# An attention walk with its fill work spread over the steps, three slots for h, and the first h loaded ahead of the tables

## The chip, the cores and the metric

One core of a Trainium2 chip runs the whole program. The metric is the device time of one execution in microseconds (us). A matmul runs on TensorE (PE; PEld is its weight load), elementwise work on VectorE (DVE), ScalarE (ACT) and GpSimd (POOL). SyncE (SP) and ScalarE issue the transfers (DMA).

## The reference

The layer takes 16 batches of 256 tokens with 512 features. Cut to what matters:

```python
h = tok(x, log_dt, log_w_real, w_imag)                # (16, 256, 512): the token mixer
q = (ln(h) @ Wq).reshape(16, 256, 16, 32 + 64)        # 16 heads: 32 plain columns, 64 rotary
c_kv = ln(h) @ Wdkv                                   # 128 latent columns
k_nope, v = split((c_kv @ Wukv).reshape(16, 256, 16, 64))
k_rope = rope(ln(h) @ Wkr)                            # one for all heads
scores = (q_nope k_nope + rope(q_rope) k_rope) / sqrt(96), causal
h = h + (softmax(scores) @ v).reshape(16, 256, 512) @ Wo
h = h + gelu(ln(h) @ proj1.T + b1) @ proj2.T + b2     # hidden width 2048
```

All is float32. `ln` is a normalisation over the features without weights.

## The kernel before

Three parts run one after the other: `token_mixer`, `attention` and `feed_forward`. The change lies in `attention` alone.

**Batches and stages.** Attention works through 16 batches. The work on a batch is cut into stages, and one list, `ORDER`, says in which order all five engines meet them. Each engine's program goes down the same list, takes the stages in which it has a part, and waits on semaphores for the others' parts. No engine reorders anything. `walk` (L653) first runs the stages of batch 0 that stand in the list as work on a next batch, then the whole list 15 times, then the part that belongs to batch 15 itself.

**Steps.** `attention_order` builds the list from steps. With heads counted from 0, step s holds the softmax sum's reciprocal and the scaling of head s-3 (`REC`), the scores of head s-1 (`S`), the exponential of head s-2 (`EXP`), then what `FILL[s]` names, then every fourth step the product with v (`PV`), and the transposes of the probabilities of head s-6 (`PT`). There are 23 steps to a batch; steps 23, 24 and 25 are steps 0, 1 and 2 of the next batch. Scores run in steps 1 to 16, exponentials in 2 to 17, `PT` in 6 to 21.

**Fill stages.** An entry (stage, 1, n) works on the next batch, (stage, 0, n) on the present one.

- `LOAD` brings h in (ScalarE issues it); `LNS` is its statistics on VectorE (L840 to L846), `LNR` a first guess of the reciprocal root on ScalarE (L757, L759), `LNN` five small Newton operations on VectorE (L852 to L860) and the normalisation on GpSimd (L706). `LN2S`, `LN2R` and `LN2N` do the same to h after attention.
- `XT` and `X2T` transpose the normalised h, four transposes each (L987). For `XT`, ScalarE makes a rounded high part (L782) and VectorE the remainder (L890); `X2T` is copied by ScalarE (L808).
- `QR` (four, rotary columns of four heads each) and `QN` (two) are 24 products of 256 columns each, `CKV` and `KR` 12 each, `KN` six. `V` is three products of 512 columns, `WO` twelve (each of these in three terms, L943 to L945).
- After a `QR`, VectorE rotates (L871, L872), GpSimd adds (L712), and SyncE issues eight transfers into `q_t` (L675), after a `QN` another eight (L682). `KRX` is GpSimd's broadcast of the rotary key into `k_t` (L738).
- After `WO`, VectorE adds h (L912); SyncE stores the sum in `LN2S` (L687) and the transposed result after `X2T` (L692).

**What limits the running ahead.** TensorE issues the scores of head n only when VectorE has reduced head n-2 (two banks of PSUM; the wait in L1022, the reduction in L919). The fill products share two banks, `shared`, in turn; each use waits until the readers of the use before the last have finished. `PV` of four heads waits until all four transposed blocks are copied (L820 on ScalarE for the heads in `PT_ACT`, L928 on VectorE for the others: 3, 5, 6, 7, 10 and 11). The scores of heads 0, 4, 8 and 12 wait for all eight transfers of their `QR`, and h has two slots.

**The beginning.** ScalarE issues ten transfers of tables (L745 to L750), waits for them (L752), and then issues the load of h of batch 0. VectorE and TensorE also start with a wait for the tables (L830, L938).

Of the kernel before, what the change touches and what calls it, by code (L numbers as in the profile page):

```python
# [33 lines left out]
KD = DIM // P  # L34
# [54 lines left out]
def token_mixer(nc, c_parts, log_dt, log_w_real, w_imag, weights, whi, wlo, ident, mixed):  # L89
# [465 lines left out]
FIRST = [(stage, 0, n) for stage, ahead, n in ORDER if ahead == 1]  # L555
LAST = [s for s in ORDER if s[1] == 0]
# [3 lines left out]
def attention(nc, mixed, whi, wlo, ident, rope_tok, rope_feat, causal, h2_dram, x2_dram):  # L560

    with ExitStack() as ctx:
# [14 lines left out]
        h_sb = sb("h_sb", [P, 2, TT, DIM])  # L577
# [32 lines left out]
        h_in = [sem(f"h_in{i}") for i in range(2)]  # L610
# [4 lines left out]
        gates = {e: sem(f"gate_{e}") for e in ("sp", "pool", "dve")}  # L615
# [11 lines left out]
        q_rope_in = [sem(f"q_rope_in{g}") for g in range(4)]  # L627
# [4 lines left out]
        def at(b, per, n):  # L632

            return b[0] * (2 * per) + (b[1] * per + n)

        def wait(eng, s, b, per, n):
            value = at(b, per, n)
            if not isinstance(value, int) or value > 0:
                eng.wait_ge(s, value)
# [6 lines left out]
        LAST_USES = {stage: (ahead, n) for stage, ahead, n in  # L646
                     [s for s in ORDER if s[0] in SHARED][-2:] + [(s, 1, n) for s, _, n in FIRST if s in SHARED][-2:]}

        def gate(eng, name):

            eng.sem_inc(gates[name], 1)

        def walk(eng, stages):  # L653

            stages(FIRST, (0, 0), True)
            for n in range(BATCH - 1):
                stages(ORDER, (0, n), False)
            stages(LAST, (0, BATCH - 1), False)
# [3 lines left out]
        @block.sync  # L662
        def _(sp):
            def rows(b, t):
                return bass.ds(b[0] * (2 * SEQ) + (b[1] * SEQ + t * P), P)

            def stages(order, base, first):
                for stage, ahead, n in order:
                    b = (base[0], base[1] + ahead)
                    if stage == "QR":  # L670
                        wait(sp, q_rope_ready, b, 4, n + 1)
                        wait(sp, done["S"], b, HEADS, 4 * n + 4 - HEADS)
                        for j in range(4):
                            for i in range(2):
                                sp.dma_start(q_t[32 * i:32 * i + 32, 4 * n + j, :],  # L675
                                             q_cos[32 * j:32 * j + 32, n % 2, i, :]).then_inc(q_rope_in[n], 16)
                    if stage == "QN":
                        wait(sp, q_nope_ready, b, 2, n + 1)
                        wait(sp, done["S"], b, HEADS, 8 * n + 8 - HEADS)
                        for i in range(2):  # L680
                            for j in range(4):
                                sp.dma_start(q_t[ROPE:DQK, 8 * n + 4 * i + j, :],  # L682
                                             q_nope[32 * j:32 * j + 32, n, i, :]).then_inc(q_nope_in[n], 16)
                    if stage == "LN2S":
                        wait(sp, h2_ready, b, 2, 2)
                        gate(sp, "sp")
                        sp.dma_start(h2_dram[bass.ds(b[0] * (2 * SEQ) + b[1] * SEQ, SEQ), :].rearrange("(t q) d -> q t d", q=P),  # L687
                                     h_sb[:, b[1] % 2]).then_inc(h2_stored, 16)
                    if stage == "X2T" and n == 1:
                        wait(sp, x2_ready, b, 2, 2)  # L690
                        gate(sp, "sp")
                        sp.dma_start(x2_dram[:, :, bass.ds(b[0] * (2 * SEQ) + b[1] * SEQ, SEQ)], x2_t[:]).then_inc(x2_stored, 16)  # L692

            walk(sp, stages)
            sp.wait_ge(h2_stored, 16 * BATCH)
            sp.wait_ge(x2_stored, 16 * BATCH)

        @block.gpsimd
        def _(pool):
            def normalise(j, b):  # L700

                wait(pool, newton[j], b, 5, 5)
                wait(pool, done["XT" if j == 0 else "X2T"], b, 2, 0)
                gate(pool, "pool")
                for t in range(TT):
                    pool.tensor_scalar(xn[j][:, t, :], h_sb[:, b[1] % 2, t, :], lnt[j][:, 4, t:t + 1],  # L706
                                       lnt[j][:, 5, t:t + 1], ALU.mult, ALU.add).then_inc(xn_ready[j], 1)
# [6 lines left out]
            def stages(order, base, first):  # L714
                for stage, ahead, n in order:
                    b = (base[0], base[1] + ahead)
                    if stage == "LNN":
                        normalise(0, b)
                    if stage == "LN2N":
                        normalise(1, b)  # L720
                    if stage == "QR":
                        add_rope(b, n)
                    if stage == "REC":

                        wait(pool, recip_ready, b, HEADS, n + 1)
                        gate(pool, "pool")
                        for t, cols in enumerate((slice(0, P), slice(P, 3 * P))):
                            ins = pool.tensor_scalar(probs[:, n % RING, cols], probs[:, n % RING, cols],  # L728
                                                     recips[:, n, t:t + 1], 1.0, ALU.mult, ALU.mult)
                        ins.then_inc(norm_ready, 1)  # L730
                    if stage == "KRX":

                        wait(pool, kr_read, b, 1, 1)
                        pool.tensor_tensor(kr_s[:], kr_a[:], kr_b[:], ALU.add).then_inc(kr_sum, 1)
                        wait(pool, kr_sum, b, 1, 1)
                        wait(pool, done["S"], b, HEADS, 0)
                        gate(pool, "pool")
                        pool.tensor_scalar(k_t[0:ROPE, :, :], kr_s[:].unsqueeze(1).to_broadcast([ROPE, HEADS, SEQ]),  # L738
                                           1.0, 0.0, ALU.mult, ALU.add).then_inc(kr_ready, 1)

            walk(pool, stages)

        @block.scalar
        def _(act):
            act.dma_start(mask[:], causal).then_inc(tables_in, 16)  # L745
            act.dma_start(cos_sin_t[:], rope_feat).then_inc(tables_in, 16)
            for j in range(4):
                rows = slice(32 * j, 32 * j + 32)
                act.dma_start(cos_q[rows, :], rope_feat[0:32, :]).then_inc(tables_in, 16)
                act.dma_start(sin_q[rows, :, :], rope_feat[ROPE:P, :].rearrange("(i f) s -> f i s", i=2)).then_inc(tables_in, 16)  # L750
            act.preload_act_table_set("natural_log_exp_and_others")
            act.wait_ge(tables_in, 160)  # L752
# [8 lines left out]
            def stages(order, base, first):  # L761
                use = 0
                for stage, ahead, n in order:
                    b = (base[0], base[1] + ahead)
                    half = b[1] % 2
                    ps = shared[use % 2]
                    use += stage in SHARED
                    if stage == "LOAD":
                        wait(act, h2_stored, b, 16, -16)
                        wait(act, xn_ready[1], b, 2, -2)  # L770
                        for t in range(TT):
                            src = mixed.rearrange("(t c a) h l -> t c h a l", t=TT, a=NA)[t, b[1]]
                            act.dma_start(h_sb[:, b[1] % 2, t, :].rearrange("q (a l) -> q a l", a=NA), src
                                          ).then_inc(h_in[b[1] % 2], 16)
                    if stage == "LNR":
                        guess(0, b)
                    if stage == "LN2R":
                        guess(1, b)
                    if stage == "XT":
# [9 lines left out]
                    if stage == "QN":  # L789
                        wait(act, done["QN"], b, 2, n + 1)  # L790
                        if b[1]:
                            act.wait_ge(q_nope_in[n], 128 * b[1])
# [500 lines left out]
```

## Time and profile before

| | us |
|---|---|
| three runs, median | 1818.61 (1816.27 to 1818.83) |
| the profiled execution | 1817.95 |
| its span, first to last instruction | 1816.2 |
| TensorE busy in the span | 1656.9 (91%) |
| VectorE, ScalarE, GpSimd busy | 790.3, 757.3, 662.0 |

The span is what the rows of the trace cover; the execution's own time has 1.75 us around it. A busy TensorE is not an engine at its peak: a matmul's record covers its way through the pipeline, so that in a packed stretch the records overlap. The distance between the starts of two matmuls is what one of them costs there. Attention takes the stretch from about 179 to 1085 us.

### The profile page before, as it was taken

Reading aid. Unit: us, or ns where it says so; the run is one execution under the profiler, and the core shown is the slowest. Engines: PE = TensorE matmul, PEld = TensorE weight load, DVE = VectorE, ACT = ScalarE, POOL = GpSimd, SP = SyncE. Lnnn points to the kernel's source line nnn. Section 1 sums busy time; section 2 is a strip of 40 time slices with the busy share of each in tenths; the row PEclk is TensorE's granted clock in tenths of the full one; section 3 lists DMA queues with packets and bytes.
Section 4 is the critical chain, followed back from the end, with each engine's and each line's share of the span. In section 5 each row is a group of like instructions: output and inputs, shape, how many; then the busy total and the mean of one; then the engine's idle time right before and its main releaser. Section 6 shows DMA issues by size and latency. Waiting matters only on the chain. (4 is left out here: it accounts for less than half of the span.)

```text
span 1816.2 us, 33017 instructions
## 1 busy us (share of the span) xinstructions
PE 1656.9 (91%) x11552; PEld 1408.4 (78%) x11552; DVE 790.3 (44%) x2378; ACT 757.3 (42%) x2054; POOL 662.0 (36%) x895
## 2 busy tenths in 40 slices
PE   1888699999999999999999959999999999999998
PEld 1888678778888778888778847888888888888887
DVE  8995356655556655556655543111111121111111
ACT  5761254554555554555554543232232323232321
POOL 2884244444454444445444439620201011111110
PEclk9999799999999999999999988999999999999999
DMA  1352112222122222122222124210101020101000
GB/s 52 118 157 86 44 45 61 63 67 66 40 58 61 64 66 67 40 59 61 63 65 68 39 63 153 92 69 0 69 0 69 0 69 0 69 3 66 15 31 23
DMA packets 101410, 104.69 MB, mean 58 GB/s; under 512 B 17056, under 2 KB 75296, under 8 KB 101280
## 3 DMA queue, kind: packets, MB, share of 16 engines
q1 hardware_dynamic: 81856, 88.15, 15.7%
q10 hardware_dynamic: 19424, 14.88, 2.8%
q8 instruction: 72, 1.18, 0.3%
q14 instruction: 58, 0.48, 0.1%
HBM read 44.24 MB, written 33.55 MB: 43 GB/s over the span
## 5 line engine op out<-in xcount | busy, mean ns | idle before, releaser
L1182 DVE TENSOR_TENSOR g_lo<-g_raw,g_hi 128x512 fp32r<-128x512 f32 x128 | 98.8, 772 | 547.2 <-ACT g_hi L1174 547.2
L1171 ACT ACTIVATE g_raw<-up_bank,b 128x512 f32<-128x512 f32 x128 | 88.1, 688 | 500.6 <-PE up_bank L1202 500.6
L943 PE MATMUL shared<-xt_hi,whi 128*128 128x256 f32 x896 | 265.7, 297 | 2.2 <-DVE xt_lo L890 1.5
L814 ACT ACTIVATE probs<-probs,neg_max 128x128 f32<-128x128 f32 (+1 forms) x512 | 227.4, 446 | 88.2 <-DVE neg_max L919 85.5
L728 POOL TENSOR_SCALAR probs<-probs,recips 128x128 f32<-128x128 f32 (+1 forms) x512 | 209.3, 424 | 133.2 <-DVE recips L924 133.2
L945 PE MATMUL shared<-xt_hi,wlo 128*128 128x256 f32 x896 | 250.1, 279 | 0.0
L944 PE MATMUL shared<-xt_lo,whi 128*128 128x256 f32 x896 | 249.9, 279 | 0.0
L1200 PE MATMUL up_bank<-x_hi,up_hi 128*128 128x512 f32 x512 | 203.6, 398 | 12.4 <-POOL up_lo L1151 11.6
L1201 PE MATMUL up_bank<-x_lo,up_hi 128*128 128x512 f32 x512 | 203.1, 397 | 0.0
L1213 PE MATMUL out_bank<-down_lo,g_hi 128*128 128x512 f32 x512 | 202.4, 395 | 0.0
L1214 PE MATMUL out_bank<-down_hi,g_lo 128*128 128x512 f32 x512 | 202.3, 395 | 0.0
L1202 PE MATMUL up_bank<-x_hi,up_lo 128*128 128x512 f32 x512 | 202.1, 395 | 0.0
L1212 PE MATMUL out_bank<-down_hi,g_hi 128*128 128x512 f32 x512 | 201.9, 394 | 0.0
L1135 POOL TENSOR_TENSOR x_lo<-x_raw,x_hi 128x512 fp32r<-128x512 f32 x28 | 35.3, 1298 | 423.4 <-ACT x_hi L1166 423.4
L943 PEld LDWEIGHTS shared<-xt_hi,whi 128*128 128x128 f32 x896 | 169.1, 189 | 11.1 <-ACT x_t L808 6.5
L919 DVE CUSTOM_DVE_ANT_0 probs<-s_bank,mask 128x128 f32<-128x128 f32 (+1 forms) x512 | 160.6, 351 | 33.8 <-PE s_bank L1025 32.2
L499 PE MATMUL ypsum<-vt,wts 128*64 128x128 f32 x2048 | 119.1, 280 | 56.6 <-DVE wts L457 46.0
L944 PEld LDWEIGHTS shared<-xt_lo,whi 128*128 128x128 f32 x896 | 169.5, 189 | 1.2
L945 PEld LDWEIGHTS shared<-xt_hi,wlo 128*128 128x128 f32 x896 | 169.2, 189 | 0.0
L499 PEld LDWEIGHTS ypsum<-vt,wts 128*64 128x64 f32 x2048 | 117.0, 142 | 58.6 <-DVE wts L457 49.7
L1025 PE MATMUL s_bank<-k_t,q_t 96*128 96x256 f32 x512 | 153.7, 382 | 0.0
L712 POOL TENSOR_TENSOR q_cos<-q_cos,q_sin 128x512 f32<-128x512 f32 x64 | 82.1, 1283 | 140.0 <-DVE q_sin L872 140.0
(164 smaller groups left out, 3096.3 us busy)
## 6 DMA issues: line engine op xcount, KB each, us to landing
q_t<-q_cos SPq DMA_DIRECT2D x512, 32.0 KB, 1.9
mixed<-ystage SPq DMA_DIRECT2D x32, 256.0 KB, 2.3
h_sb<-mixed ACTq DMA_DIRECT2D x32, 256.0 KB, 3.3
q_t<-q_nope SPq DMA_DIRECT2D x256, 32.0 KB, 1.9
h_dram<-h_sb SPq DMA_DIRECT2D x16, 512.0 KB, 2.8
x_dram<-x_t SPq DMA_DIRECT2D x16, 512.0 KB, 3.4
x_raw<-x_dram SPq DMA_DIRECT2D x32, 256.0 KB, 5.7
res<-h_dram SPq DMA_DIRECT2D x8, 1024.0 KB, 5.6
```

The lines of the kernel that those rows point to most:

```text
L499: last = pe.matmul(ypsum[p][rows, e, :], wts[:, b, (r * TT + t) * HE + he, :], v[:, b, t * HE + he, :], start=s == 0 and r == 0, stop=s == ...
L728: ins = pool.tensor_scalar(probs[:, n % RING, cols], probs[:, n % RING, cols], recips[:, n, t:t + 1], 1.0, ALU.mult, ALU.mult)
L814: ins = act.activation(probs[:, n % RING, cols], probs[:, n % RING, cols], ACT.Exp, bias=neg_max[:, n, t:t + 1], scale=-1.0, accum_out=sum ...
L943: pe.matmul(out, lh, rh, start=n == 0, stop=False)
L944: pe.matmul(out, lh, rl, start=False, stop=False)
L945: last = pe.matmul(out, ll, rh, start=False, stop=n == len(pairs) - 1)
L1200: pe.matmul(up_bank[m % 2][:], up_hi[:, m, k, :], x_hi[:, k, :], start=k == 0, stop=False)
L1201: pe.matmul(up_bank[m % 2][:], up_hi[:, m, k, :], x_lo[:, k, :], start=False, stop=False)
L1202: last = pe.matmul(up_bank[m % 2][:], up_lo[:, m, k, :], x_hi[:, k, :], start=False, stop=k == KD - 1)
L1212: pe.matmul(out_bank[t][:], g_hi[:, m % G, rows], down_hi[:, m, :], start=m == 0, stop=False)
L1213: pe.matmul(out_bank[t][:], g_hi[:, m % G, rows], down_lo[:, m, :], start=False, stop=False)
L1214: last = pe.matmul(out_bank[t][:], g_lo[:, m % G, rows], down_hi[:, m, :], start=False, stop=m == NM - 1)
```

## The change

- `FILL` is laid out anew. The output product, the second normalisation and its transposes of a batch (`WO`, `LN2S`, `LN2R`, `LN2N`, `X2T`) are no longer done at the end of their own batch, but in steps 3 to 12 of the next one (ahead = -1). `QR`, `QN` and `WO` are cut into two halves, written `"QR/"` and `"QR"`, that stand in different steps; both halves write one bank, and the readers come after the second. `QR` 3 moves from step 4 to steps 7 and 8, `KRX` from 21 to 18.
- `h_sb` has three slots, since h of a batch is now needed until step 8 of the next one.
- `q_rope_in` has one semaphore to a head instead of one to four heads, and each head's scores wait for their own two transfers. The scores of head 0 wait for the first `KN` alone, those of head 8 for the second.
- `walk` becomes the generator `batches`, which runs the list for n = -1 to 16 and leaves out stages whose batch does not exist. The `sem_inc` on `gates` are gone.
- SyncE issues the load of h of batch 0 first and the ten tables behind it. Of the engines only VectorE waits for the tables, ahead of its `KR`, `QR` and `S` stages of batch 0.

```diff
-EARLY = 4
+EARLY = 3
 FILL = {
-    4: [("LOAD", 1, 0), ("QR", 0, 3)],
-    6: [("LNS", 1, 0)],
-    7: [("LNR", 1, 0)],
-    8: [("LNN", 1, 0)],
-    10: [("XT", 1, 0)],
-    11: [("XT", 1, 1)],
-    13: [("QR", 1, 0)],
-    14: [("CKV", 1, 0), ("KR", 1, 0)],
-    16: [("QN", 1, 0)],
-    17: [("QR", 1, 1)],
-    18: [("QN", 1, 1)],
-    20: [("V", 1, 0)],
-    21: [("KRX", 1, 0)],
-    22: [("KN", 1, 0), ("V", 1, 1)],
-    STEPS: [("KN", 1, 1), ("WO", 0, 0), ("WO", 0, 1), ("LN2S", 0, 0)],
-    STEPS + 1: [("LN2R", 0, 0), ("LN2N", 0, 0)],
-    STEPS + 2: [("QR", 1, 2)],
-    STEPS + 3: [("X2T", 0, 0), ("X2T", 0, 1)],
+    3: [("LOAD", 1, 0), ("WO/", -1, 0)],
+    4: [("WO", -1, 0)],
+    5: [("WO/", -1, 1), ("LNS", 1, 0)],
+    6: [("WO", -1, 1), ("LN2S", -1, 0), ("LNR", 1, 0)],
+    7: [("QR/", 0, 3), ("LNN", 1, 0), ("LN2R", -1, 0)],
+    8: [("QR", 0, 3), ("LN2N", -1, 0)],
+    9: [("XT", 1, 0)],
+    10: [("XT", 1, 1)],
+    11: [("X2T", -1, 0)],
+    12: [("X2T", -1, 1)],
+    13: [("QR/", 1, 0)],
+    15: [("QR", 1, 0)],
+    16: [("CKV", 1, 0)],
+    17: [("KR", 1, 0)],
+    18: [("QN/", 1, 0), ("KRX", 1, 0)],
+    19: [("QN", 1, 0), ("V", 1, 0)],
+    20: [("KN", 1, 0), ("QN/", 1, 1)],
+    21: [("QN", 1, 1), ("V", 1, 1)],
+    22: [("QR/", 1, 1)],
+    STEPS: [("QR", 1, 1), ("KN", 1, 1)],
+    STEPS + 1: [("QR/", 1, 2)],
+    STEPS + 2: [("QR", 1, 2)],
 }
...
-        h_sb = sb("h_sb", [P, 2, TT, DIM])
+        h_sb = sb("h_sb", [P, 3, TT, DIM])
...
+        def batches():
+            for n in range(-1, BATCH + 1):
+                use = 0
+                for stage, ahead, part in ORDER:
+                    if 0 <= n + ahead < BATCH:
+                        yield stage, n + ahead, part, use % 2
+                    use += stage in SHARED
...
         def _(sp):
+            for t in range(TT):
+                sp.dma_start(h_sb[:, 0, t, :].rearrange("q (a l) -> q a l", a=NA),
+                             mixed.rearrange("(t c a) h l -> t c h a l", t=TT, a=NA)[t, 0]).then_inc(h_in[0], 16)
+            sp.dma_start(cos_sin_t[:], rope_feat).then_inc(tables_in, 16)
...
         def _(act):
-            act.wait_ge(tables_in, 160)
...
+                if stage == "LOAD" and b > 0:
+                    wait(act, h2_stored, b, 16, -32)
+                    wait(act, xn_ready[1], b, 2, -4)
...
         def _(dve):
-            dve.wait_ge(tables_in, 160)
...
+                for j in range(4):
+                    if n >= 2:
+                        dve.wait_ge(q_rope_in[4 * n - 8 + j], 32 * (b + 1))
+                    elif b:
+                        dve.wait_ge(q_rope_in[4 * n + 8 + j], 32 * b)
...
+                if b == 0 and stage in ("KR", "QR", "S"):
+                    dve.wait_ge(tables_in, 160)
...
         def _(pe):
-            pe.wait_ge(tables_in, 160)
...
+                if whole == "WO":
+                    wait(pe, o_lo_ready, b, 4, 4)
+                    for i in halves(stage):
+                        last = three(ps[:], [((o_hi[:, g, tile], o_lo[:, g, tile]), weight(WO + g * DIM, DIM))
+                                             for g in range(2 * i, 2 * i + 2)], first=i == 0, final=i == 1)
+                if stage == "S":
+                    if n == 0:
+                        wait(pe, kr_ready, b, 1, 1)
+                    pe.wait_ge(q_rope_in[n], 32 * (b + 1))
+                    if n % 8 == 0:
+                        wait(pe, kn_act, b, 2, n // 8 + 1)
+                        wait(pe, kn_dve, b, 2, n // 8 + 1)
+                        pe.wait_ge(q_nope_in[n // 8], 128 * (b + 1))
```

## Rows read from the trace of the kernel before

**Rows 1.** The page: the span of the profiled execution.
```profile
span 1816.2 us, 33017 instructions
```

**Rows 2.** TensorE's waits, whole span: us in total, times, longest.
```profile
PE shared L987 <- POOL xn L706: 47.4, 32, 17.5
PE s_bank L1024 <- DVE neg_max L919: 20.9, 31, 1.7
```

**Rows 3.** Three stretches: us; busy PE, PEld, DVE, ACT, POOL; TensorE clock; DMA.
```profile
218.90:274.60 55.70, 52.41 (x394) 45.35 (x395) 29.09 (x118) 27.15 (x91) 23.97 (x40) 0.94 0.18 46
274.60:1034.70 760.10, 710.88 (x5630) 618.75 (x5629) 449.17 (x1806) 399.41 (x1330) 356.65 (x588) 1.00 0.21 59
1034.70:1093.10 58.40, 35.84 (x266) 28.32 (x264) 27.07 (x119) 26.97 (x91) 20.98 (x41) 0.87 0.25 81
```

**Rows 4.** TensorE in time, batch 4: start us, us, what, idle before and releaser.
```profile
452.38 0.49 PE L1033 MATMUL pt_bank<-ident,probs 128*128 128x128 f32 x3
453.82 0.46 PE L1024 MATMUL s_bank<-k_t,q_t 96*128 96x128 f32 x2 [0.95 <-DVE neg_max L919]
...
460.45 0.49 PE L1033 MATMUL pt_bank<-ident,probs 128*128 128x128 f32 x3
460.78 0.39 PE L1024 MATMUL s_bank<-k_t,q_t 96*128 96x128 f32 x2
...
461.28 0.44 PE L943 MATMUL shared<-xt_hi,whi 128*128 128x256 f32 x1
...
464.17 0.49 PE L1033 MATMUL pt_bank<-ident,probs 128*128 128x128 f32 x3
...
486.40 0.47 PE L943 MATMUL shared<-whi,o_hi 128*128 128x512 f32 x1 [0.26 <-DVE o_lo L931]
...
492.00 0.38 PE L1024 MATMUL s_bank<-k_t,q_t 96*128 96x128 f32 x2
```

**Rows 5.** VectorE in time, batch 4.
```profile
451.11 1.28 DVE L840 BATCH_NORM_STATS2 stats<-h_sb 128x6 f32<-128x512 f32 x2
...
452.91 0.16 DVE L924 RECIPROCAL recips<-sums 128x2 f32<-128x2 f32 x1
...
453.59 0.16 DVE L924 RECIPROCAL recips<-sums 128x2 f32<-128x2 f32 x1
...
454.21 0.23 DVE L852 TENSOR_TENSOR lnt<-lnt 128x2 f32<-128x2 f32 x1
454.48 0.42 DVE L854 TENSOR_TENSOR lnt<-lnt 128x2 f32<-128x2 f32 x1
...
455.41 0.16 DVE L924 RECIPROCAL recips<-sums 128x2 f32<-128x2 f32 x1
...
464.37 0.69 DVE L871 TENSOR_TENSOR q_cos<-shared,cos_q 128x512 f32<-128x512 f32 x1 [1.07 <-PE shared L945]
...
465.57 0.55 DVE L928 COPY probs_t<-pt_bank 128x384 f32<-128x384 f32 x1
```

**Rows 6.** Line L854 on VectorE, all batches: duration min, median, max.
```profile
L854 DVE TENSOR_TENSOR lnt<-lnt x32: 160/163/421, 191.4 to 1077.7; 128x2 f32<-128x2 f32 x32
```

**Rows 7.** SyncE's issues after a QN; then median us from issue to landing.
```profile
474.44 4.95 SPq L682 DMA_DIRECT2D q_t<-q_nope  x8
...
q_t<-q_cos SPq DMA_DIRECT2D x512, 32.0 KB, 1.9
...
x_raw<-x_dram SPq DMA_DIRECT2D x32, 256.0 KB, 5.7
```

**Rows 8.** Attention's beginning: ScalarE's issues, SyncE's first QN issues, VectorE.
```profile
178.92 0.33 ACTq L745 DMA_DIRECT2D mask<-causal  x1
...
185.03 0.96 ACTq L773 DMA_DIRECT2D h_sb<-mixed  x2
...
210.43 5.03 SPq L682 DMA_DIRECT2D q_t<-q_nope  x8
...
188.78 1.29 DVE L840 BATCH_NORM_STATS2 stats<-h_sb 128x6 f32<-128x512 f32 x2 [22.45 <-DMA h_sb<-mixed]
```

More of the change, by code:

```diff
@@ L554 @@
 ORDER = attention_order(FILL)
-FIRST = [(stage, 0, n) for stage, ahead, n in ORDER if ahead == 1]
-LAST = [s for s in ORDER if s[1] == 0]
 SHARED = ("XT", "CKV", "KR", "QN", "QR", "KN", "V", "WO", "X2T")
@@ L609, in attention @@
         tables_in = sem("tables_in")
-        h_in = [sem(f"h_in{i}") for i in range(2)]
+        h_in = [sem(f"h_in{i}") for i in range(3)]
         stat_done, var_ready, guess_ready, newton, xn_ready = (
@@ L614, in attention @@
             for n in ("stat_done", "var_ready", "guess_ready", "newton", "xn_ready"))
-        gates = {e: sem(f"gate_{e}") for e in ("sp", "pool", "dve")}
         done = {k: sem(f"done_{k}") for k in SHARED + ("S", "PT", "PV")}
@@ L626, in attention @@
                   "o_hi_ready", "o_lo_ready"))
-        q_rope_in = [sem(f"q_rope_in{g}") for g in range(4)]
+        q_rope_in = [sem(f"q_rope_in{h}") for h in range(HEADS)]
         q_nope_in = [sem(f"q_nope_in{i}") for i in range(2)]
@@ L632, in at @@
         def at(b, per, n):
-            return b[0] * (2 * per) + (b[1] * per + n)
+            return b * per + n
         def wait(eng, s, b, per, n):
             value = at(b, per, n)
-            if not isinstance(value, int) or value > 0:
+            if value > 0:
                 eng.wait_ge(s, value)
@@ L644, in attention @@
                  "KN": [(kn_act, 2), (kn_dve, 2)], "V": [(v_ready, 2)], "WO": [(h2_ready, 2)], "X2T": [(x2_ready, 2)]}
[L646 to L658, printed above, removed]
+        def batches():
[5 more added lines that the diff above has]
+                    use += stage in SHARED
         block = ctx.enter_context(nc.Block())
@@ L663, in _ @@
         def _(sp):
[L664 to L672, printed above, removed]
-                        for j in range(4):
[L674 to L692, printed above, removed]
@@ L694, in _ @@
-            walk(sp, stages)
+            for t in range(TT):
[3 more added lines that the diff above has]
+            for j in range(4):
+                rows = slice(32 * j, 32 * j + 32)
+                sp.dma_start(cos_q[rows, :], rope_feat[0:32, :]).then_inc(tables_in, 16)
+                sp.dma_start(sin_q[rows, :, :], rope_feat[ROPE:P, :].rearrange("(i f) s -> f i s", i=2)).then_inc(tables_in, 16)
@@ new lines, in _ @@
+            sp.dma_start(mask[:], causal).then_inc(tables_in, 16)
+            for stage, b, n, bank_use in batches():
+                if stage == "QR":
+                    wait(sp, q_rope_ready, b, 4, n + 1)
+                    wait(sp, done["S"], b, HEADS, 4 * n + 4 - HEADS)
+                    for j in range(4):
+                        for i in range(2):
+                            sp.dma_start(q_t[32 * i:32 * i + 32, 4 * n + j, :],
+                                         q_cos[32 * j:32 * j + 32, n % 2, i, :]).then_inc(q_rope_in[4 * n + j], 16)
+                if stage == "QN":
+                    wait(sp, q_nope_ready, b, 2, n + 1)
+                    wait(sp, done["S"], b, HEADS, 8 * n + 8 - HEADS)
+                    for i in range(2):
+                        for j in range(4):
+                            sp.dma_start(q_t[ROPE:DQK, 8 * n + 4 * i + j, :],
+                                         q_nope[32 * j:32 * j + 32, n, i, :]).then_inc(q_nope_in[n], 16)
+                if stage == "LN2S":
+                    wait(sp, h2_ready, b, 2, 2)
+                    sp.dma_start(h2_dram[bass.ds(b * SEQ, SEQ), :].rearrange("(t q) d -> q t d", q=P),
+                                 h_sb[:, b % 3]).then_inc(h2_stored, 16)
+                if stage == "X2T" and n == 1:
+                    wait(sp, x2_ready, b, 2, 2)
+                    sp.dma_start(x2_dram[:, :, bass.ds(b * SEQ, SEQ)], x2_t[:]).then_inc(x2_stored, 16)
@@ L712, in add_rope @@
                 pool.tensor_tensor(q_cos[:, n % 2], q_cos[:, n % 2], q_sin[:, n % 2], ALU.add).then_inc(q_rope_ready, 1)
[L714 to L739, printed above, removed]
@@ L741, in _ @@
-            walk(pool, stages)
+            for stage, b, n, bank_use in batches():
+                if stage == "LNN":
+                    normalise(0, b)
+                if stage == "LN2N":
+                    normalise(1, b)
+                if stage == "QR":
+                    add_rope(b, n)
+                if stage == "REC":
+                    wait(pool, recip_ready, b, HEADS, n + 1)
+                    for t, cols in enumerate((slice(0, P), slice(P, 3 * P))):
+                        ins = pool.tensor_scalar(probs[:, n % RING, cols], probs[:, n % RING, cols],
+                                                 recips[:, n, t:t + 1], 1.0, ALU.mult, ALU.mult)
+                    ins.then_inc(norm_ready, 1)
+                if stage == "KRX":
+                    wait(pool, kr_read, b, 1, 1)
+                    pool.tensor_tensor(kr_s[:], kr_a[:], kr_b[:], ALU.add).then_inc(kr_sum, 1)
+                    wait(pool, kr_sum, b, 1, 1)
+                    wait(pool, done["S"], b, HEADS, 0)
+                    pool.tensor_scalar(k_t[0:ROPE, :, :], kr_s[:].unsqueeze(1).to_broadcast([ROPE, HEADS, SEQ]),
+                                       1.0, 0.0, ALU.mult, ALU.add).then_inc(kr_ready, 1)
@@ L743, in _ @@
         @block.scalar
         def _(act):
[L745 to L750, printed above, removed]
             act.preload_act_table_set("natural_log_exp_and_others")
-            act.wait_ge(tables_in, 160)
@@ L828, in _ @@
         @block.vector
         def _(dve):
-            dve.wait_ge(tables_in, 160)
             def statistics(j, b):
-                h = h_sb[:, b[1] % 2]
+                h = h_sb[:, b % 3]
                 wait(dve, xn_ready[j], b, 2, 0)
                 if j == 0:
-                    dve.wait_ge(h_in[b[1] % 2], b[0] * 32 + (b[1] // 2 * 32 + 32))
+                    dve.wait_ge(h_in[b % 3], b // 3 * 32 + 32)
                 else:
@@ L866, in rotate @@
                 wait(dve, done["QR"], b, 4, n + 1)
-                if n >= 2:
-                    dve.wait_ge(q_rope_in[n - 2], 128 * (b[1] + 1))
-                elif b[1]:
-                    dve.wait_ge(q_rope_in[n + 2], 128 * b[1])
+                for j in range(4):
+                    if n >= 2:
+                        dve.wait_ge(q_rope_in[4 * n - 8 + j], 32 * (b + 1))
+                    elif b:
+                        dve.wait_ge(q_rope_in[4 * n + 8 + j], 32 * b)
                 dve.tensor_tensor(q_cos[:, n % 2], x, cos_q[:].unsqueeze(1).to_broadcast([P, 2, SEQ]), ALU.mult)
@@ L936, in _, with three @@
         @block.tensor
         def _(pe):
-            pe.wait_ge(tables_in, 160)
-            def three(out, pairs, width=None):
+            def three(out, pairs, first=True, final=True):
                 for n, ((lh, ll), (rh, rl)) in enumerate(pairs):
-                    pe.matmul(out, lh, rh, start=n == 0, stop=False)
+                    pe.matmul(out, lh, rh, start=first and n == 0, stop=False)
                     pe.matmul(out, lh, rl, start=False, stop=False)
-                    last = pe.matmul(out, ll, rh, start=False, stop=n == len(pairs) - 1)
+                    last = pe.matmul(out, ll, rh, start=False, stop=final and n == len(pairs) - 1)
@@ L946, in three, with halves @@
                 return last
+            def halves(stage):
+                return (0,) if stage.endswith("/") else (1,)
             def weight(col, width):
```

380 lines of the change are left out of this document (172 added, 208 removed).

## The prediction

> **What bounds the kernel now.** I read the page first, then TensorE's waits, then stretches of attention, then single batches in time on each engine. The page says that the profiled execution's span is 1816.2 us [rows 1], with 91% of it under a TensorE record. The waits say which engine TensorE stands for: in 31 of its waits for the normalised h it loses 47.4 − 17.5 = 29.9 us, in one 17.5 us at attention's beginning, and 20.9 us in 31 waits for the score reduction [rows 2].
>
> The stretches are cut where TensorE starts the scores of head 0. From batch 1's to batch 15's it takes 760.1 us [rows 3], that is 14 periods of 54.3 us, at full clock. In one period VectorE is busy 449.17 / 14 = 32.1 us, ScalarE 28.5, GpSimd 25.5: none is full, and TensorE is the only engine that could bound a period. But it does not run packed. Steps 7 to 9 have no fill product, and there TensorE runs into the other engines. A packed transpose group to the next scores is 460.78 − 460.45 = 0.33 us; the same pair with a wait in it is 453.82 − 452.38 = 1.44 us, so the 0.95 us gap costs 1.1 us [rows 4], since the packed matmuls' overlap is lost too. Two more such places (the first `XT` and the first `X2T`, which wait for GpSimd's h) cost 1.1 to 1.2 us each by the same subtraction, and six small ones between 0.3 and 0.6 us (the wait ahead of `WO`, 0.26 us of gap, is one [rows 4]) 2.4 us together. So 3.4 + 2.4 = 5.8 us of each period are waits, and 48.5 us are TensorE's own work.
>
> **The change part by part.** I count from profile times and correct to the runs' median at the end.
>
> *TensorE's work* stays: the same 402 matmul records in a batch. Halving `QR`, `QN` and `WO` puts eight more boundaries between products into a period. A score group ahead of a product costs 461.28 − 460.78 = 0.50 us, no more than ahead of a transpose, so I take them at nothing; at most they cost 8 × 0.05 us. Nine more waits on `q_rope_in` in a batch lie on TensorE's sequencer, behind running matmuls: nothing.
>
> *The steps as laid out.* A whole `QR` is 464.17 − 461.28 = 2.9 us, half 1.4; a `WO` is (492.00 − 486.40) / 2 = 2.8 us, half 1.4 [rows 4]. Scores with packed transposes are about 0.9, `XT` or `X2T` 0.55, a `PV` 0.8. With step 1 at 0, step 3 begins at 4.0, step 6 at 9.9, 7 at 12.2, 8 at 14.5, 9 at 16.8, 10 at 18.3. There is a fill product in each step from 3 to 25 but 14. The old stalls of steps 7 to 9 go if the other engines keep up with this.
>
> *The two normalisations* now overlap. VectorE's costs back to back: statistics 452.91 − 451.11 = 1.8 us, reciprocal and score reduction 454.21 − 453.59 = 0.6, Newton 455.41 − 454.21 = 1.2, a rotation 465.57 − 464.37 = 1.2, a copy 0.5 [rows 5]; an addition of h or a remainder of `XT` is one 512-wide operation, 0.6. The new queue: `LNS` in step 5 ends at 11.0, the reduction of head 5 at 11.6, the second `WO` addition 12.0 to 12.6, `LN2S` to 14.6, head 6 at 15.2, `LNN` at 16.3, head 7 at 16.9, the rotation of `QR` 3 at 18.1, `LN2N` 19.1, head 8 at 19.7, `XT` remainder 20.3, copy of head 3's transposes 20.8. TensorE wants them as follows. Head 8's scores at 16.8 need head 6 (15.2): in time. Head 9's at 18.3 need head 7 (16.9): in time. The first `XT` at 17.4 needs the first half of h, 16.3 + 0.8: in time, just. `PV` 0 at 19.4 needs the copy at 20.8 and begins at 20.9: **a new stall of 1.5 us**. What stood late in the old layout (h for `XT`, reductions) is early; what is late next is this copy, queued behind VectorE's normalisations. After it VectorE has room: steps 11 to 14 give it 1.1 us each.
>
> *ScalarE* has 0.9 us for an exponential pair and 0.5 to 0.6 for a copy; steps 9 to 12 ask 1.5 to 2.4 us of it against TensorE's 1.45 to 2.3, and TensorE's stall gives it the rest. 0.0 to 0.7 us; I take 0 within the stall.
>
> *Banks.* `QR` 2 begins 1.25 us after `QR` 1 ended in the same bank, and the rotation needs 1.2 us and some 0.3 for semaphores and pipeline: 0.3 us. `PV` 1 stands right behind the copy of head 7: 0.2 us. Period: 48.5 + 1.5 + 0.3 + 0.2 = **50.5 us**.
>
> *Transfers.* SyncE's queue now has `QR` 0, `QN` 0, `QN` 1, `QR` 1, `QR` 2, h store, `QR` 3, x store. Eight issues take 4.95 us, a landing 1.9 us [rows 7]. `QN` 0 lands 2.1 us before head 0's scores; behind it `QN` 1's eight end at 1.2, so `QR` 1 is issued from 2.0 and head 4 lands at 5.2, for 7.9. `QR` 3, moved four steps later, is rotated at 18.1, added by GpSimd (which first ends head 5's scaling) at 20.0, and head 12 lands at 23.2; its scores come at about 26. All covered, by 2 to 3 us, thanks to a wait per head. With the old wait for all eight head 4 would stand at 8.9 and lose 1 us. h's own load (step 3) has two steps, some 4 us, as long as its landing took at the beginning (188.78 − 185.03 = 3.75 us [rows 8]).
>
> *The beginning.* h was issued at 185.03; now it is the first issue, where the mask's was, at 178.92: **6.1 us** earlier, and the chain to the first `XT` moves with it. The tables land some 5 us behind and are needed by the first rotation, 12 us later. The time from the first `XT` to head 0's scores was 25.7 us. In the new order those scores wait for the first `KN` only, but for `QN` 0's transfers: 210.43 + 5.03 + 1.9 = 217.4 against 218.9 [rows 3, 8]: **1.5 us**.
>
> *Batch 0.* It took 55.7 us from scores to scores, at a mean clock of 0.94 [rows 3]. It has no `WO` and `X2T` of a batch before it now: 50.5 − 5.6 − 1.1 − 1.5 (no `LN2S`, no stall) = 42.3 us; TensorE then runs thin in steps 3 to 6 and 11 to 12 and is held by ScalarE and by head 4's transfer, 2 us. 44.2 against 55.7: **11.5 us**. If the clock falls again as it did in that stretch, 3 us less.
>
> *Batch 15* pays that work back in its own steps 3 to 12. Old `PV` 0 began 17.8 us after head 0's scores; new 20.1 by the queue above without the first normalisation, and the `X2T` copies add 1 us: **−3.3 us**. The tail from the last `WO`, and feed_forward, stay.
>
> Sum: 14 × (54.3 − 50.5) = 53.2, + 6.1 + 1.5 + 11.5 − 3.3 = 69.0 us. The execution of 1817.95 us becomes 1749; the median of the runs lies 0.7 above it, so 1750.
>
> *A rule against the change.* Line L854 reads two tiny SBUF tensors, takes 0.16 us as a rule and up to 0.42 [rows 6], and the 0.42 of batch 4 fell beside a GpSimd scaling [rows 5]. The Trainium skill, "GPSIMD Engine Reference", section 1 (Specifications), has GpSimd share its SBUF interfaces with VectorE, with contention where VectorE reads two SBUF inputs. By that rule the trace agrees. The new layout puts more of VectorE's Newton operations beside GpSimd; that is the second rival.
>
> **The rivals.**
>
> 1. *All stalls go* (chance 0.20). VectorE's queue is shorter than I count, since its additions start early; period 48.5 to 49.5. With 48.5: 69.0 + 14 × 2.0 = 97 us, 1721. For it: every bound but one above is met. Against: head 3's copy is 1.5 us late by VectorE's own rows.
>
> 2. *VectorE's queue in steps 5 to 9 is later still* (0.26). Eight Newton operations with two SBUF inputs at 0.42 instead of 0.16 us give 2.1 us more ahead of `PV` 0; period 52.6, gain 15.8 + 14 × 1.7 = 39.6, so 1778. For it: the 0.42 us row. Against: 0.163 is the median.
>
> 3. *The change's outer parts only* (0.03): new waits as large as the old ones, period 54.3: 1818 − 15.8 = 1802.
>
> 4. *Slower: rope and plain-query transfers land late* (0.04). h's store, x's store, h's load and `QR` 3 now fall into ten steps. Once a landing takes 1.9 + x us, head 0, head 4 and head 12 each wait in every batch, 3x − 8.4 in all (slacks 2.1, 2.8, 3.5). It decides when this passes 3.8 + 15.8 / 14 = 4.9 us, at a landing of 6.4 us; at 7 us it is 6.9 us, the period 57.4 and the time 1817.95 − 15.8 + 14 × 3.1 = 1846. For it: with full queues a landing of 5.7 us is on record [rows 7]. Against: those were 256 KB each; the median of these is 1.9, and the DMA share in attention is 0.21 [rows 3].
>
> **How the numbers follow.** The forecast (period 49.5 to 51.5, 1736 to 1764) has 0.44; 0.03 is left for what I do not see, a third of it on the far side. Faster by over 0.2% (about what a measurement of this kernel can tell from no change): 0.44 + 0.20 + 0.26 + 0.03 + 0.01 = 0.94; slower 0.05; same 0.01. The range goes from rival 1's value, 1722, to 1785, past rival 2's 1778 for one more contended operation or two in each batch.
>
> **What would show it.** In the profile after: starts of head 0's scores 50.5 us apart; no wait of TensorE for h (L706's successor) after the first; a wait ahead of `PV` 0, ended by VectorE's copy of transposes, about 1.5 us once a batch; the first `XT` near 187; the first h statistics near 182.7. Wrong would be: waits for `q_t` transfers on the scores, waits for reductions in steps 7 to 9 as before, or a batch of more than 52.6 us.

## The result and the profile after

| | before | after |
|---|---|---|
| median of the runs, us | 1817.44 (1815.15 to 1818.83) | 1791.28 (1789.97 to 1795.12) |
| profiled execution, its span | 1817.95, 1816.2 | 1789.97, 1788.2 |
| TensorE, VectorE busy in the span | 1656.9, 790.3 | 1654.3, 812.5 |

The ratio is 0.9864 (95% interval 0.9845 to 0.9884): 1.4% faster. Forecast was 1750, with a range of 1722 to 1785. The direction was right; the gain is 26 us where 69 were forecast, and the time lies outside the range.

The page after, its span and the clock granted to TensorE in 40 slices (tenths):

```profile
span 1788.2 us, 32933 instructions
...
PEclk9999799999999999999999979999999999999999
```

TensorE's waits after (us in total, times, longest) answer to [rows 2]:

```profile
PE pv_bank L1011 <- issue: 39.1, 18, 2.8
PE shared L955 <- POOL xn L702: 16.2, 2, 11.1
...
PE s_bank L993 <- DMA q_t<-q_cos: 2.5, 1, 2.5
```

The waits for the normalised h fell from 32 to 2, and those for score reductions are gone. In their place stands a wait ahead of `PV` in each batch, for which the view names no releaser. Within the 14 periods it is 34.7 us in 14 waits.

The stretches after, cut at the first `XT` and at head 0's scores of batches 0, 1 and 15 (us; busy by engine; TensorE's clock; DMA), answer to [rows 3]:

```profile
185.40:208.50 23.10, 21.30 (x146) 19.56 (x147) 6.14 (x11) 5.32 (x10) 6.39 (x4) 0.86 0.10 24
208.50:257.90 49.40, 46.15 (x370) 41.76 (x371) 28.12 (x117) 27.29 (x91) 24.00 (x40) 0.93 0.19 47
257.90:1004.50 746.60, 711.09 (x5631) 638.94 (x5630) 469.67 (x1807) 403.85 (x1330) 357.08 (x588) 0.98 0.21 61
```

The 14 periods take 746.6 us for 760.1, that is 53.3 us for 54.3; 50.5 were forecast. VectorE is busy 20.5 us longer for the same operations, of which 15.5 us are the small Newton operations of the normalisations, and the clock's mean fell from 1.00 to 0.98. Batch 4 in time on TensorE, and then on VectorE and GpSimd (start us, us, what, idle before):

```profile
438.31 0.49 PE L1002 MATMUL pt_bank<-ident,probs 128*128 128x128 f32 x3
...
439.29 0.60 PE L955 MATMUL shared<-ident,xn 128*128 128x128 f32 x4
442.35 0.86 PE L1011 MATMUL pv_bank<-probs_t,v_sb 128*32 128x256 f32 x16 [2.45 <-issue]
```

```profile
438.50 0.42 DVE L831 TENSOR_TENSOR lnt<-lnt 128x2 f32<-128x2 f32 x1
438.95 1.22 DVE L833 TENSOR_SCALAR lnt<-lnt 128x2 f32<-128x2 f32 x1
...
441.09 0.69 DVE L866 TENSOR_TENSOR xt_lo<-shared,xt_hi 128x512 fp32r<-128x512 f32 x1
441.70 0.55 DVE L903 COPY probs_t<-pt_bank 128x384 f32<-128x384 f32 x1
...
438.88 1.27 POOL L708 TENSOR_TENSOR q_cos<-q_cos,q_sin 128x512 f32<-128x512 f32 x1
```

The transposes of head 3 end at 438.8, their copy on VectorE begins at 441.70, and `PV` 0 follows it at 442.35. In front of the copy stands the Newton chain of the second normalisation. One of its operations, on two numbers per partition, takes 1.22 us, from 438.95 to 440.17; GpSimd's rotary addition runs from 438.88 to 440.15. The operation ends when the addition does. From batch 1 on it is so in each batch: one Newton operation of 1.21 to 1.26 us under the addition of `QR` 3, beside a usual 0.17. Not every small operation is held: the reciprocal below, on as many numbers, ran in the midst of such an addition in its usual time, and so did the other 15 reciprocals that fell under one (0.158 to 0.163 us).

```profile
425.55 1.28 POOL L708 TENSOR_TENSOR q_cos<-q_cos,q_sin 128x512 f32<-128x512 f32 x1 [3.79 <-DVE q_sin L850]
...
426.00 0.16 DVE L899 RECIPROCAL recips<-sums 128x2 f32<-128x2 f32 x1
```

Last, two stretches at the same wait in batch 1 (same columns as above), the wait and what follows it:

```profile
278.00:281.00 3.00, 0.63 (x7) 0.30 (x9) 2.93 (x14) 1.46 (x5) 2.47 (x5) 0.95 0.12 30
281.00:284.00 3.00, 3.00 (x23) 2.17 (x16) 1.29 (x5) 1.34 (x6) 1.86 (x5) 0.50 0.21 52
```

After a stretch with 0.63 us of TensorE's work in three, the clock is at half, 1.2 GHz, while there is work to do. In the 14 periods it fell nine times; periods with a fall take 53.8 to 54.3 us, those without 52.2 to 52.4.

### The profile page after: what moved, and what is told of

Read it like the earlier page. It is cut to its first block and busy times, and to the rows that moved or that the text cites. A ratio compares the mean times of both kernels' runs of the same rounds, so it can differ in the third digit from the quotient of the medians.

```text
span 1788.2 us, 32933 instructions
## 1 busy us (share of the span) xinstructions
PE 1654.3 (93%) x11552; PEld 1431.1 (80%) x11552; DVE 812.5 (45%) x2378; ACT 761.9 (43%) x2054; POOL 661.1 (37%) x895
## 5 line engine op out<-in xcount | busy, mean ns | idle before, releaser
L916 PE MATMUL shared<-xt_hi,whi 128*128 128x256 f32 x896 | 278.8, 311 | 1.8 <-DVE xt_lo L866 1.5
L499 PE MATMUL ypsum<-vt,wts 128*64 128x128 f32 x2048 | 121.0, 283 | 53.3 <-DVE wts L457 44.9
L994 PE MATMUL s_bank<-k_t,q_t 96*128 96x256 f32 x512 | 159.9, 395 | 0.0
```

The lines of the kernel that those rows point to most:

```text
L499: last = pe.matmul(ypsum[p][rows, e, :], wts[:, b, (r * TT + t) * HE + he, :], v[:, b, t * HE + he, :], start=s == 0 and r == 0, stop=s == ...
L916: pe.matmul(out, lh, rh, start=first and n == 0, stop=False)
```

## The experiments

Medians are from four runs each; ratios are to the kernel before on the same chip. Periods are the mean of 14 from head 0's scores of batch 1 to those of batch 15 in the profiled execution.

**e1.** Who copies head 3's transposes.

```diff
-PT_ACT = (0, 1, 2, 4, 8, 9, 12, 13, 14, 15)
+PT_ACT = (0, 1, 2, 3, 4, 8, 12, 13, 14, 15)
```

> Head 3's transposes are copied by ScalarE instead of VectorE, head 9's the other way round; all else as in the changed kernel. Theory A (the wait ahead of PV 0 is VectorE's queue, and the clock falls follow from that wait): the 2.5 us gap ahead of PV 0 shrinks to under 0.3 us, at most 0.5 us comes back as a wait of head 10's scores for the reduction of head 8, no clock fall is left in the periods, a period goes from 53.3 to about 50.1 us, the whole from 1790 to about 1744. Rival B (the clock falls come from the layout, whatever the wait): the gap goes, the falls stay, period 51.2, about 1759. Rival C (VectorE's lateness only moves on): the gap goes and head 10's scores wait 2 us instead, time within 10 us of the changed kernel.

Measured: 1750.55 us, ratio 0.9637 (0.9618 to 0.9655); period 50.5 us, no clock fall in the 14 periods. Its stretch from batch 1 to batch 15, and what is left of waits:

```profile
257.40:964.10 706.70, 702.60 (x5631) 625.57 (x5630) 462.94 (x1807) 397.06 (x1330) 357.21 (x588) 1.00 0.23 64
```

```profile
PE s_bank L993 <- DVE neg_max L894: 3.1, 14, 0.6
...
PE pv_bank L1011 <- issue: 1.4, 2, 1.0
```

One exchange in a tuple is worth 41 us. Theory A holds in kind: the 39.1 us ahead of `PV` are 1.4, 3.1 us come back, nearly all ahead of head 10's scores, and the falls are gone with the wait. The period is 0.4 us longer than it said, the time 7 us.

**e2.** The second Newton chain ahead of the rotation.

```diff
-    8: [("QR", 0, 3), ("LN2N", -1, 0)],
+    8: [("LN2N", -1, 0), ("QR", 0, 3)],
```

> In step 8, LN2N stands ahead of QR 3, so that the second Newton chain runs before the rotation and no longer beside GpSimd's rotary addition. Theory A (one Newton operation is held for the whole of that addition, 1.22 instead of 0.17 us): no Newton operation over 0.45 us is left, the gap ahead of PV 0 goes from 2.5 to about 1.4 us, as the prediction had it; period down by 1.1 us, and by 2.2 if the clock falls go with it: 1757 to 1774. Rival D (VectorE is late for its own work, the addition only coincides): the gap stays at 2.3 to 2.5 us and the time within 3 us of the changed kernel.

Measured: 1780.05 us, ratio 0.9802 (0.9784 to 0.9821). A miss in size: period 52.4 us, five clock falls for nine. The chain now runs beside GpSimd's normalisation and its scaling of probabilities, and four of its five operations are still lengthened, each by less:

```profile
433.73 0.49 DVE L833 TENSOR_SCALAR lnt<-lnt 128x2 f32<-128x2 f32 x1
434.26 0.30 DVE L835 TENSOR_TENSOR lnt<-lnt 128x2 f32<-128x2 f32 x1
434.59 0.42 DVE L837 SCALAR_TENSOR_TENSOR lnt<-meanvar,lnt 128x2 f32<-128x2 f32 x1
```

The gap ahead of `PV` 0 went to 1.07 us, but 0.75 us (mean) appeared ahead of the second `XT`, whose bank waits for the rotation that is now later. Periods without a fall take 51.8 us, only 0.4 less. The 1.22 us operation is gone with the addition out of its way, but the whole chain takes 1.89 us (433.12 to 435.01) for 2.27 before: shorter holds by other GpSimd operations took the place of the long one. So the edit took 0.4 us off the chain and 0.4 us off the period, and it does not show what the period would be without any hold.

**e3.** Work for TensorE in the wait.

```diff
+        pad_bank = bank("pad_bank", [P, SEQ])
...
                 if stage == "PV":
+                    if n == 0:
+                        for k in range(16):
+                            pe.matmul(pad_bank[:], whi[:, WUK:WUK + P], whi[:, WUV:WUV + SEQ], start=k == 0, stop=k == 15)
```

> Added work whose result nobody reads: 16 products of 256 columns into a bank of their own, between the second XT and PV 0, some 1.9 us that lie inside the 2.7 us wait. Theory A (the clock falls come from TensorE standing in that wait): PV 0 begins at the same distance as before, the clock falls go, every period is 52.2 us instead of a mean of 53.3, time down by 12 to 17 us. Rival B: the falls stay and the time is the same or up to 5 us more.

Measured: 1779.44 us, ratio 0.9795 (0.9776 to 0.9814), 12 us faster than the changed kernel with 256 more products in the program. The same stretch, and the place in batch 4:

```profile
259.80:991.40 731.60, 722.73 (x5854) 653.74 (x5853) 469.66 (x1807) 401.88 (x1330) 357.04 (x588) 1.00 0.22 62
```

```profile
436.49 2.15 PE L1007 MATMUL pad_bank<-whi 128*128 128x256 f32 x16
439.18 0.86 PE L1015 MATMUL pv_bank<-probs_t,v_sb 128*32 128x256 f32 x16 [0.54 <-issue]
```

The mean period is 52.3 us, the clock 1.00 in all 14. `PV` 0 still begins 3.05 us behind the second `XT` (436.13 to 439.18), so only TensorE's standing idle is gone. The falls follow from that idleness and cost 53.33 − 52.26 = 1.07 us in the mean period.

**e4.** e1 and e2 together.

> e1 and e2 together. Theory A: the reductions of heads 7 and 8 come 1.1 us earlier than in e1, head 10's scores wait for nothing; period 49.6 us, about 1737. Rival C: as e1, nothing gained by the second edit.

Measured: 1753.60 us, ratio 0.9657 (0.9638 to 0.9676), period 50.7 us. No gain on e1 (0.2% the other way, within the intervals), as rival C had it: the wait ahead of head 10's scores is gone, and one of 0.73 us ahead of the second `XT` is there, as in e2. The chain, 1.9 us here, only moved from behind the rotation to ahead of it.

**e5.** The changed kernel with the layout of before, otherwise as it is (halves stand next to each other).

```diff
-EARLY = 3
+EARLY = 4
 FILL = {
+    4: [("LOAD", 1, 0), ("QR/", 0, 3), ("QR", 0, 3)],
...
+    STEPS: [("KN", 1, 1), ("WO/", 0, 0), ("WO", 0, 0), ("WO/", 0, 1), ("WO", 0, 1), ("LN2S", 0, 0)],
+    STEPS + 1: [("LN2R", 0, 0), ("LN2N", 0, 0)],
+    STEPS + 2: [("QR/", 1, 2), ("QR", 1, 2)],
+    STEPS + 3: [("X2T", 0, 0), ("X2T", 0, 1)],
 }
```

> The changed kernel with the layout of before (halves next to each other, output product and second normalisation at the end of their own batch, QR 3 in step 4, KRX in 21, EARLY 4); the early h, one semaphore per head, three slots and the code's new form stay. Theory A (outside the beginning the change is the layout): periods of 54.3 us as before, time of before less 6 to 9 us: 1806 to 1809. Rival E (the per-head waits or the dropped semaphore increments shorten the periods by themselves): periods under 53.8 us, time under 1800.

Measured: 1792.65 us, ratio 0.9879 (0.9863 to 0.9896), as fast as the changed kernel within the intervals. Theory A falls: on top of the rest, the layout that gives the change its name brought nothing measurable; the rest of the edit alone reaches the whole gain.

```profile
211.10:262.70 51.60, 49.28 (x393) 43.69 (x394) 29.94 (x120) 27.98 (x93) 23.96 (x40) 1.00 0.20 51
262.70:1011.20 748.50, 708.99 (x5629) 622.12 (x5628) 446.93 (x1806) 398.15 (x1330) 356.36 (x588) 1.00 0.21 60
```

Its periods are 53.5 us, 0.8 under before; within the 14 periods the waits for h are 15.2 us for 23.4 before. Batch 0 keeps its clock and takes 51.6 us for 55.7. Whether the old layout would gain from e1's copy as well, no run shows; its waits ahead of `PV` are only 2.3 us in all.

**e9, e10.** What in the new code does that. e9 puts the increments of `gates` back into e5, e10 also a wait of `QR` 3 for both banks' last readers, as the old walk had it.

```diff
+                    gate(dve, "dve")
...
+                if stage == "QR/" and n == 3:
+                    wait(pe, x2_ready, b - 1, 2, 2)
```

> e5 (the new code with the layout of before) with the semaphore increments of before put back on SyncE, GpSimd and VectorE. Theory J (half of the 0.83 us that the new code saves in a period is these increments, which stand between a wait and the operation behind it: in before's trace a statistics operation starts 0.15 us after what it waits for, in e5's 0.03): period from 53.46 to 53.8 to 53.9 us, 5 to 7 us slower than e5, 1798 to 1800. Rival K (the increments are free and the periods differ by the per-head waits): within 2 us of e5.

> e9, and QR 3 of a batch also waits for the copy of the second X2T of the batch before, as it did through the walk's first use of each bank (it waited for both last users, not only for its own bank's). Theory J: this is the other half, the start of QR 3 moves from 0.55 to 0.96 us behind head 3's scores, period 54.2 to 54.3 us as in before, 1804 to 1807, the rest to before being the beginning and batch 0. Rival K: no change to e9.

Measured: e9 1802.96 us, ratio 0.9931 (0.9914 to 0.9947), period 54.1; e10 1806.26 us, ratio 0.9946 (0.9928 to 0.9964), period 54.4.

```profile
262.50:1019.40 756.90, 708.43 (x5630) 621.56 (x5629) 449.24 (x1806) 399.62 (x1330) 356.66 (x588) 1.00 0.21 60
```

```profile
261.50:1023.70 762.20, 712.38 (x5630) 621.04 (x5629) 449.41 (x1806) 399.74 (x1330) 358.05 (x588) 1.00 0.21 59
```

Theory J holds in kind, and its size for e9 was a miss (0.35 to 0.45 us and at most 1800 us expected): the increments cost 0.6 us in a period, the wait for the wrong bank 0.4, and the two bring the period back to before's 54.3, or 0.15 above it. From e5 to e9, by the starts of the matmuls in batch 4, the distance from head 2's scores to the first `X2T` grew from 1.10 to 1.44 us, from head 9's to the first `XT` from 1.59 to 1.76, from head 2's transposes to head 8's scores from 1.25 to 1.38: the increments count where TensorE waits at the end of a chain. In e10, `QR` 3 begins 0.90 us behind head 3's scores for 0.47.

**e6.** e1 with the beginning of before (ScalarE: tables, wait, h).

> e1 with the beginning of before: ScalarE issues the ten tables, waits for them and then issues the load of h of batch 0; SyncE issues neither. Theory A: the first XT comes 6.1 us later and everything behind it as well, 1756 to 1757 against 1750.5 of e1. Rival F (the first stretch waits for transfers into q_t or for a low clock anyway, so that an early h is lost again): under 3 us slower than e1.

Measured: 1757.79 us, ratio 0.9689 (0.9673 to 0.9705). 7.2 us slower than e1 in the medians (9 by the ratios), and head 0's scores of batch 0 begin at 215.6 for 208.7. The early h is worth 7 us or a little more and is not lost again.

**e7.** e1 with `QR` 1 and `QN` 1 changed over.

```diff
-    20: [("KN", 1, 0), ("QN/", 1, 1)],
-    21: [("QN", 1, 1), ("V", 1, 1)],
-    22: [("QR/", 1, 1)],
-    STEPS: [("QR", 1, 1), ("KN", 1, 1)],
+    20: [("KN", 1, 0), ("QR/", 1, 1)],
+    21: [("QR", 1, 1), ("V", 1, 1)],
+    22: [("QN/", 1, 1)],
+    STEPS: [("QN", 1, 1), ("KN", 1, 1)],
```

> e1 with QR 1 and QN 1 changed over (QR 1 in steps 20 and 21, QN 1 in 22 and 23), so that SyncE issues the rope transfers of heads 4 to 7 ahead of QN 1's. Theory A (in batch 0 head 4's scores stand 2.5 us for a transfer queued behind QN 1's, and the clock fall behind it follows): batch 0's wait and its clock fall go, 4 to 5.5 us faster than e1 (1745 to 1747), periods unchanged at 50.4 to 50.5 us. Rival G (the wait only moves to head 8, which needs QN 1): within 1.5 us of e1.

Measured: 1752.92 us, ratio 0.9658 (0.9642 to 0.9674), not faster than e1.

```profile
210.30:255.30 45.00, 43.78 (x371) 39.30 (x371) 28.28 (x117) 27.09 (x92) 24.03 (x40) 1.00 0.20 50
255.30:966.50 711.20, 702.37 (x5631) 627.04 (x5630) 462.93 (x1806) 397.64 (x1331) 358.57 (x588) 1.00 0.23 64
```

Batch 0 takes 45.0 us for e1's 48.8, with the wait for head 4's transfer and the clock fall gone, as theory A said. But each later period is 50.8 for 50.5 us, because `QN` 1 now waits 0.35 us for the rotation of the `QR` next to it: 711.2 − 706.7 = 4.5 us. Theory A's "periods unchanged", and with it the time, is the miss.

**e8.** e1 with one wait for the transfers of four heads.

```diff
-                    pe.wait_ge(q_rope_in[n], 32 * (b + 1))
+                    if n % 4 == 0:
+                        for h in range(n, n + 4):
+                            pe.wait_ge(q_rope_in[h], 32 * (b + 1))
```

> e1 with the scores of heads 0, 4, 8 and 12 waiting for the transfers of all their four heads, as in the kernel before. Theory A (the spread layout lives on the finer semaphore): head 4 waits 1.0 us and head 12 3.7 us for transfers in each batch, period 50.5 + 4.7 = 55.2 us, with clock falls 56: 1815 to 1830, no better than before. Rival H (transfers have room, as the prediction's slacks of 2 to 3 us for the first head say, and head 12 waits under 1 us): period up by at most 2 us, 1780 or less.

Measured: 1827.78 us, ratio 1.0070 (1.0053 to 1.0087), period 55.6 us, slower than before by 0.7%. Theory A holds in kind: in the mean of the 14 periods head 4's scores wait 0.85 us and head 12's 2.5 (3.7 expected), and the clock's mean there is 0.97, with falls in 12 of the 14.

```profile
PE s_bank L995 <- DMA q_t<-q_cos: 56.4, 31, 4.6
```

**e11, e12.** Toward a better version: e11 is e1 with head 7's copy on ScalarE and head 8's on VectorE; e12 is e11 with `LN2N` in step 9 behind `XT` 0.

> e1, and ScalarE copies head 7's transposes instead of head 8's. PV 1 stands right behind head 7's copy and waited 0.94 - 0.55 = 0.4 us for VectorE. Theory A (each PV waits for the last copy of its four heads, by whichever engine's queue is longer): start to start from head 13's scores to PV 1 falls below 0.75 us, period 50.2 us, 1745 to 1748. Rival L (ScalarE's queue is as late there): no change to e1.

> e11, and LN2N in step 9 behind the first XT instead of in step 8 behind QR 3, so that the second Newton chain no longer stands ahead of the reduction of head 8 nor beside GpSimd's rotary addition. Theory A: no wait is left on head 10's scores (0.2 us gap, 0.4 us start to start in e1), period 49.8 us, 1739 to 1743. Rival L: h of the second normalisation then comes too late for the first X2T, which waits 0.3 to 1 us: as e11 or slower.

Measured: e11 1750.03 us, ratio 0.9636 (0.9620 to 0.9652), period 50.4; e12 1748.62 us, ratio 0.9627 (0.9611 to 0.9643), period 50.4. Both times lie above what theory A said, and in e11 neither theory has the reason. The distance from head 13's scores to `PV` 1, by matmul starts, went from 0.86 to 0.75 us only. But no queue holds that copy up: on VectorE in e1 and on ScalarE in e11 it begins 0.04 us after head 7's transposes end, and the engine had stood idle before it. The wait is the copy's own 0.56 us on VectorE, 0.49 on ScalarE, and what passes behind it (0.10 and 0.06 us). In e12 head 10's scores wait for nothing, but the first `X2T` stands 0.56 us for its h (rival L). These three are equal within their intervals and beat before by 3.6 to 3.7% and the changed kernel by some 40 us.

## Why the prediction was wrong, step by step

| term | forecast | in the traces |
|---|---|---|
| first `XT` earlier | 6.1 | 193.2 − 185.4 = 7.8, of it 1.5 because the token mixer ended earlier in this execution (first issue at 177.46 for 178.92 [rows 8]; in e5 it was 178.85 again) |
| first `XT` to head 0's scores | 1.5 | 25.7 − 23.1 = 2.6 |
| batch 0 | 11.5 | 55.7 − 49.4 = 6.3 |
| 14 periods | 53.2 | 760.1 − 746.6 = 13.5 |
| batch 15 and what follows | −3.3 | 781.5 − 783.7 = −2.2 |
| sum | 69.0 | 28.0 |

**The periods are the miss**, 40 of 41 us. Batch 0 missed another 5, and the other three rows beat the forecast by 4 us together, 1.5 us of it by the luck of an early token mixer. TensorE's own work of 48.5 us was nearly right: a period without a clock fall is 52.2, less 2.6, 0.4 and 0.4 us of waits, 48.8. The stalls of [rows 4] went as said, and the new one came where it was put, ahead of `PV` 0 behind VectorE's copy. Two terms were wrong:

- *Its size*, 1.5 us forecast, 2.6 measured (`PV` 0 begins 3.06 us behind the second `XT`, where 0.44 is the step from a packed transpose group to the next group). The queue can be followed from head 0's scores of batch 4 (419.61): the rotation of `QR` 3 is done at 18.7 us where 18.1 was forecast, and TensorE is late by as much; then `LN2N` is done at 20.9 for 19.1, `XT`'s remainder at 22.1 for 20.3, and `PV` 0 begins at 22.7 for 20.9. So the added lateness arises in `LN2N` alone. It was counted at 1.0 us, though the prediction's own Newton row gives 1.2, and takes 2.3, because GpSimd's addition holds one operation for 1.05 us and a scaling another for 0.25. [Rows 6] gave a maximum of 0.42, and rival 2 priced eight operations at that. But 0.42 was only the length of the GpSimd scaling that stood beside it in before; beside a longer GpSimd operation the hold is longer. The mechanism was the second rival's, the price per operation was not a constant to be multiplied. The Trainium skill, "GPSIMD Engine Reference", section 1 (Specifications), says that the SBUF interfaces are shared and names VectorE instructions with two SBUF inputs or in a two-port mode; the trace agrees for L831, which has two such inputs and was held; L833, held longest, has one, and whether it runs in such a mode no row shows.
- *The clock* was taken as full in all 14 periods, as in [rows 3], and that is the step with no term at all: 1.1 us a period, 15 us in all. The old layout had three waits of about 1 us in a batch (0.6 to 1.3) and kept its clock; the new one has one wait of 2.5 us and loses it in nine batches of 14. e3 shows it alone.

Together 1.1 + 1.1 + 0.2 (`PV` 1 waits 0.4, not 0.2) + 0.1 (`QR` 2) + 0.3 (own work) = 2.8 us, the difference of 53.3 and 50.5. e1 takes wait and falls away, and its period is 50.5. That this is the forecast's number, too, and e1's time of 1750.55 the forecast's 1750, is a coincidence: e1 has not the stall of 1.5 us that the forecast counted, but smaller ones ahead of `PV` 1, `QR` 2 and the scores of heads 10 and 12, and the slightly larger own work.

**Batch 0** was to gain 11.5 us. Head 4's scores stood 2.5 us for a transfer (2.0 were counted in all for a thin TensorE), and the clock fell behind it, the 3 us that the text names and does not count. e7 has neither and takes 45.0 us, where 44.2 were forecast.

**What the sum left out and needed.** That the dropped increments and the old wait for both banks were worth 1.0 us a period was not seen: "nothing" stood for them by not being there. They were part of the 5.8 us of stalls, so the forecast of 48.5 us did not need them; the explanation does. With the layout alone undone (e5) the time is the same. If TensorE's own work is 48.8 us there too, the layout took away 53.5 − 48.8 = 4.7 us of waits and brought 3.4 us of waits and 1.1 us of slow clock.

**Transfers.** Past batch 0 all were covered, as forecast. By the landings in e1's trace (medians of 14 batches) the transfers of head 0 land 3.4 us ahead of its scores, of head 4 3.9, of head 12 1.9, where 2.1, 2.7 and 2.8 were forecast. Without the finer semaphore even e1's better copy would not have kept the kernel ahead of the old one (e8); the text priced that for head 4 alone, at 1 us, and missed head 12, which waits 2.5 us.

## What to carry to other kernels

When work is spread evenly over one engine, add up the other engines' queues between two of its waits: a stretch where three chores of VectorE meet makes one long stall out of several short ones, and that can cost clock as well. Some small operations on VectorE can be held until a GpSimd operation ends, so their price is the longest GpSimd operation that may stand beside them, not the longest duration seen. And undo each part of a change by itself: here the part in the title was worth nothing until one copy changed engines.

## What the runs showed of the hardware

- A Newton operation of VectorE (TENSOR_TENSOR or TENSOR_SCALAR on 128 x 2 elements in SBUF) took 0.17 us alone, up to 0.44 under a 0.48 us GpSimd scaling, 1.22 under a 1.27 us GpSimd addition, and ended within 0.03 us of it. A RECIPROCAL of the same size took 0.16 us under the same addition, 16 times of 16.
- TensorE's clock stayed at 2.4 GHz through the old layout's idle gaps of about 1 us (at most 1.3), and fell to 1.2 GHz behind nine of 14 gaps of about 2.5 us; each fall cost 1.7 us. With gaps of 0.5 to 0.9 us (e3) there was none, with 0.7 and 1.1 us in a row (e2) five.
- The 39 semaphore increments of a batch, each between a wait and the operation behind it, cost 0.6 us in a period of 53.5 (e9).
